# A graph layer with a 16-expert mixture on one core: the edge network's first product and its bias, from 64-row to 128-row products

**Trace summary.** One profiled execution on the slowest core, in us unless ns is written; L12 is line 12 of the kernel. 1 busy time (PEld: TensorE's weight loads), 2 busy tenths in 40 slices (PEclk: granted clock), 3 DMA queues, 4 the chain that ended last, 5 costly groups with the idle time before them and its releaser, 6 DMA issues.

```text
span 1237.9 us, 24322 instructions
## 1 busy us (share of the span) xinstructions
PE 1123.3 (91%) x8316; PEld 994.0 (80%) x8316; DVE 757.6 (61%) x1197; ACT 661.6 (53%) x1011; POOL 840.1 (68%) x781
## 2 busy tenths in 40 slices
PE   4896799999999999999999997997459999999992
PEld 2454688888888888888888887996359999999992
DVE  7765365555555555555555552575857777777770
ACT  3452456566655555566556552442027666676661
POOL 5877657888888888888877874640246677767752
PEclk9997899999999999999999998997689999999996
DMA  7212434444444444444444430122318988898864
GB/s 228 65 43 60 116 110 122 126 127 126 128 126 126 122 124 123 128 124 128 128 124 124 124 84 2 52 94 77 102 61 224 239 226 230 230 241 228 229 144 121
DMA packets 117243, 165.20 MB, mean 133 GB/s; under 512 B 16945, under 2 KB 89702, under 8 KB 117094
## 3 DMA queue, kind: packets, MB, share of 16 engines
q1 hardware_dynamic: 85494, 95.12, 25.8%
q0 software_dynamic: 31104, 68.19, 21.5%
q10 hardware_dynamic: 560, 0.79, 0.2%
HBM read 145.55 MB, written 21.68 MB: 135 GB/s over the span
## 4 chain that ended last, share of the span: by engine, by line
PE 85%; issue 3%; POOL 3%; DVE 3%; ACT 1%; another core or an unknown queue 1%; SPq 1%; DMA 1%; DVEq 0%; POOLq 0%; PEld 0%; ACTq 0%; PEldq 0%
PE ps L1413 24%; PE ps L1424 15%; PE ps L1581 15%; PE ps L1593 7%; PE ps L1399 7%; PE ps L1408 3%; PE ps L1468 3%; PE ps L1340 2%; PE ps L1485 2%; PE ps L1476 1%; PE ps L1568 1%; PE ps L1499 1%; PE ps L1349 1%; PE ps L1333 1%
## 5 line engine op out<-in xcount | busy, mean ns | idle before, releaser
L1413 PE MATMUL ps<-fr 128*128 128x256 f32 x2352 | 309.8, 288 | 3.3 <-issue 3.2
L1413 PEld LDWEIGHTS ps<-fr 128*128 128x128 f32 x2352 | 288.8, 191 | 29.1 <-issue 28.7
L588 POOL DMA_INDIRECT big<-xn_rows,srcs x200 | 249.4, 1247 | 70.3 <-issue 61.4
L588 POOL DMA_INDIRECT hgx<-xn_rows,srcs x192 | 239.3, 1246 | 65.6 <-issue 57.9
L1082 DVE TENSOR_TENSOR fr<-h1f,fr 128x1024 fp32r<-128x1024 f32 x98 | 121.0, 1234 | 265.7 <-issue 224.2
L733 ACT ACTIVATE h1f<-ps,b 128x512 f32<-128x512 f32 x196 | 124.3, 684 | 256.9 <-PE ps L1399 232.0
L1424 PEld LDWEIGHTS ps<-oh,big 128*128 128x128 f32 x1568 | 182.7, 192 | 35.9 <-issue 34.0
L1424 PE MATMUL ps<-oh,big 128*128 128x96 f32 x1568 | 198.4, 280 | 1.4 <-DVE big L1103 1.4
L1581 PE MATMUL ps<-fr 128*128 128x256 f32 x1536 | 192.0, 285 | 2.7 <-issue 1.4
L1581 PEld LDWEIGHTS ps<-fr 128*128 128x128 f32 x1536 | 188.6, 194 | 3.3 <-issue 1.8
L1278 DVE TENSOR_TENSOR fr<-big,fr 128x1024 fp32r<-128x1024 f32 x96 | 117.4, 1223 | 30.0 <-ACT fr L843 24.1
(11 more groups left out here) (196 smaller groups left out, 1394.4 us busy)
## 6 DMA issues: line engine op xcount, KB each, us to landing
big<-in_w SPq DMA_DIRECT2D x128, 256.0 KB
rbf<-in_rbf SPq DMA_DIRECT2D x196, 128.0 KB
big<-in_w SPq DMA_DIRECT2D x32, 512.0 KB
xn_rows<-xn SPq DMA_DIRECT2D x38, 128.0 KB, 1.7
big<-xn_rows,srcs POOLq DMA_INDIRECT x200
out<-out_rows SPq DMA_DIRECT2D x1, 3125.0 KB, 12.7
hgx<-xn_rows,srcs POOLq DMA_INDIRECT x192
out_rows<-x_nodes SPq DMA_DIRECT2D x3, 768.0 KB, 3.7
```

Of the source, the lines that this page charges most:

```text
L588: pool.indirect_dma_start(hg[i % HB][:, s, :], None, xn_d[:, :], bass.IndirectOffsetOnAxis(srcs[:, col:col + 1], 0))\
L1413: last = mm(ps[:, 2 + 4 * p + s // 2, (s % 2) * D:(s % 2 + 1) * D], h1s[p][a][:, c, s * P:(s + 1) * P], W2s[b][:, c, :], start=False, stop ...
```

**Old kernel.**

- time, median of 3 (lowest to highest): 1237.28 us (1236.6 to 1240.32)
- the profiled execution: its time, its span: 1239.72 us, 1237.9 us
- TensorE products, weight loads: busy: 1123.3 us (91%), 994.0 us (80%)
- VectorE, ScalarE, GpSimd: busy: 757.6 us (61%), 661.6 us (53%), 840.1 us (68%)
- between 200 and 700 us: TensorE, VectorE, ScalarE, GpSimd busy: 500.00, 291.50, 294.95, 401.35 of 500 us; granted clock 1.00
- chain of waits that ended last: TensorE, issue: 85%, 3% of the span
- the same by line: L1413, L1424, L1399, L1408: 24%, 15%, 7%, 3%

**Task.**

```python
xn = layernorm(x)                                     # 3125 nodes x 256
gate = sigmoid(silu(rbf @ W1 + b1) @ W2 + b2)         # 50000 edges: rbf has 64 features, W1 is 64 x 256, W2 256 x 256
aggr = segment_sum(gate * xn[src], dst)               # messages summed by target node; dst is sorted
gnn  = xn + silu(concat([xn, aggr]) @ U1 + c1) @ U2 + c2
x = x + gnn + mix(xn)                                 # mix: a linear attention of 4 heads
x = x + ffn(layernorm(x))                             # 16 experts, the 2 best of each node, hidden size 512
```

**Change tried.** The features are stored stacked twice by the host, so that one DMA of 128 partitions a group replaces two of 64. After ScalarE's copy to fp32r in all 128 partitions, VectorE overwrites partitions 64 to 127 with the low parts. One tile then holds the high parts above the low parts, and each product contracts over all 128 rows: against the high part of W1 (standing twice) and against its low part, two products for each of the two banks, four in place of six, and low x low is now part of the sum. The bias, of high and low part in the two halves of the partitions, is added in the same way by products of 128 rows, two as before.

```diff
--- before.py
+++ after.py
@@ -175,7 +175,7 @@
 
         fr = sb("fr", [P, 12 * 1024 + 128], f32r)
         h1s = [[part(fr, EG * DC * (2 * i + k), DC, EG) for k in range(2)] for i in range(2)]
-        rbs = [[part(fr, (4096, 10752)[k] + EG * i, EG) for k in range(2)] for i in range(2)]
+        rbs = [part(fr, 4096 + EG * i, EG) for i in range(2)]
         b2r = part(fr, 11776, 2 * D)
         pick = part(fr, 12288, P)
         W1s = [part(fr, 5120 + D * k, D) for k in range(2)]
@@ -405,9 +405,7 @@
             def edges(n0, h0):
                 def load(i, j, p):
                     sp.wait_ge(s_rlo, n0 + i + 1)
-                    for half in range(2):
-                        sp.dma_start(rbf[p][half * RB:(half + 1) * RB, :],
-                                     rbf_d[ds(i, 1), :, :].rearrange("a r e -> (a r) e")).then_inc(s_rbf[p], 16)
+                    sp.dma_start(rbf[p][:, :], rbf_d[ds(i, 1), :, :].rearrange("a r e -> (a r) e")).then_inc(s_rbf[p], 16)
                 in_pairs(sp, NG, load)
             sp.wait_ge(s_flag, 1)
             edges(0, 0)
@@ -722,9 +720,9 @@
             act.wait_ge(s_sq, NT + 2)
             def edges(n0, h0):
                 def rbf_high(i, j, p):
-                    act.wait_ge(s_rbf[p], (h0 + j + 1) * 32)
+                    act.wait_ge(s_rbf[p], (h0 + j + 1) * 16)
                     act.wait_ge(s_w1, (n0 + i) * 2 + 2)
-                    act.copy(rbs[p][0], rbf[p][:, :]).then_inc(s_rhi, 1)
+                    act.copy(rbs[p], rbf[p][:, :]).then_inc(s_rhi, 1)
 
                 def silu(i, p):
                     act.wait_ge(s_hlo, n0 + i + 1)
@@ -1027,9 +1025,9 @@
                     dve.tensor_copy(flag[:, :], ps[:, 7, 0:1]).then_inc(s_flag, 1)
                 if t == NT + 3:
                     dve.wait_ge(s_whi, 3)
-                    link(dve.tensor_reduce(v_p[:, 0:1], ident[:, :].rearrange("p (a b) -> p a b", b=32)[:, :, 0], X, ALU.add))
+                    link(dve.tensor_reduce(v_p[:, 0:1], ident[:, :].rearrange("p (a b) -> p a b", b=RB)[:, :, 0], X, ALU.add))
                     dve.tensor_copy(pick, v_p[:, 0:1].to_broadcast([P, P]))
-                    for q in (slice(32, 64), slice(96, P)):
+                    for q in (slice(RB, P),):
                         dve.tensor_tensor(b2r[q, :], b2bc[q, :, :].rearrange("p s d -> p (s d)"), b2r[q, :].bitcast(f32),
                                           ALU.subtract)
                     dve.tensor_tensor(W1s[1], W1[:, :], W1s[0].bitcast(f32), ALU.subtract)
@@ -1075,7 +1073,9 @@
             def edges(n0, w0, w_n, base, rel_t, mix=(nothing, nothing, nothing)):
                 def rbf_low(i, p):
                     dve.wait_ge(s_rhi, n0 + i + 1)
-                    dve.tensor_tensor(rbs[p][1], rbf[p][:, :], rbs[p][0].bitcast(f32), ALU.subtract).then_inc(s_rlo, 1)
+                    q = slice(RB, P)
+                    dve.tensor_tensor(rbs[p][q, :], rbf[p][q, :], rbs[p][q, :].bitcast(f32), ALU.subtract)\
+                        .then_inc(s_rlo, 1)
 
                 def h1_low(i, p):
                     dve.wait_ge(s_hhi, n0 + i + 1)
@@ -1393,19 +1393,15 @@
                 def up(i, p):
                     pe.wait_ge(s_rlo, n0 + i + 3)
                     pe.wait_ge(s_silu, (n0 + i) * 2 + 4)
-                    for a, b in PARTS:
-                        for m in range(DC):
-                            q = slice(m * RB, (m + 1) * RB)
-                            last = mm(ps[:, m, :], W1s[b][q, m * P:(m + 1) * P], rbs[p][a][q, :],
-                                      start=(a, b) == PARTS[0], stop=(a, b) == PARTS[-1])
-                            if (a, b) == PARTS[-1]:
-                                last.then_inc(s_w1, 1)
+                    for m in range(DC):
+                        for k in range(2):
+                            last = mm(ps[:, m, :], W1s[k][:, m * P:(m + 1) * P], rbs[p], start=k == 0, stop=k == 1)
+                        last.then_inc(s_w1, 1)
 
                 def gates(i, p):
                     pe.wait_ge(s_th, n0 + i + 1)
                     for b in range(2):
-                        q = slice(b * RB, (b + 1) * RB)
-                        mm(ps[:, 2 + 4 * p + b, :], pick[q, :], b2r[q, :], start=True, stop=False)
+                        mm(ps[:, 2 + 4 * p + b, :], pick, b2r, start=True, stop=False)
                     pe.wait_ge(s_hlo, n0 + i + 2)
                     for s in range(ET):
                         for c in range(DC):
@@ -1634,7 +1630,7 @@
         "src": edge_columns(src, 0),
         "dst": edge_columns(dst, FAR),
         "first": np.asarray(dst)[::EG].reshape(1, NG),
-        "rbf": rbf.reshape(NG, EG, RB).transpose(0, 2, 1),
+        "rbf": np.tile(rbf.reshape(NG, EG, RB).transpose(0, 2, 1), (1, P // RB, 1)),
         "W1": L0_gnn_W1, "b1": np.asarray(L0_gnn_b1).reshape(DC, P).T, "W2": L0_gnn_W2, "b2": L0_gnn_b2,
         "U1": L0_gnn_U1, "c1": np.asarray(L0_gnn_c1).reshape(DC, P).T, "U2": L0_gnn_U2, "c2": L0_gnn_c2,
         "wq": L0_mix_wq,
```

**Forecast.** TensorE was taken to set the pace at 6.34 us a group. Streaming counted as a draw, and switches saved 0.38 us a group, times 97 about 37 us, giving 1201 us, range 1191 to 1217.

**Effect.** Run time went down by 1.8%.

| | kernel before | changed kernel |
|---|---|---|
| median (lowest to highest) of 10 runs each | 1241.01 us (1236.6 to 1244.61) | 1218.18 us (1208.41 to 1225.49) |
| ratio, 95% interval | | 0.9817 [0.9781, 0.9853] |
| the same two kernels timed again, later | 1242.42 us (1236.64 to 1246.37) | 1263.51 us (1257.91 to 1266.77) |
| ratio, 95% interval | | 1.0152 [1.0105, 1.0200] |

The first comparison is the one that the prediction was made for: 23 us faster, one microsecond outside the range. The second belongs to the result as well: the same code, on another occasion, was 21 us slower than the kernel before. On which chip the first comparison ran is not on record, so whether the chip or the occasion makes the difference is not shown.

A forecast was written before the change was run, and what follows sets the result against it.

The forecast's parts named there:

- TensorE's four lines are the path: Steady edge stage: TensorE has no idle time, and its four lines alone make the chain, 6.34 us a group.
- The gain is in the switches: Between 64- and 128-row products the next weight load is not hidden; scatter and hidden x W2 save 0.38 us a group.
- Streaming is a draw: Features' and bias products: six full-height streams at 0.22 us take 1.32 us, equal to 0.89 + 0.43 before.
- GpSimd's slack will shrink along: GpSimd's four gathers fill the period, but some are stretched (1.93 us) while VectorE works; that slack was expected to shrink.
- The rival that the gathers would hold the time near 1235 us: Edge stage: GpSimd's gathers do not shrink and the time stays near 1235 us; chance of within 0.3%: 0.06.
- The strongest way to slower: Full-height 512-column products at 0.43 us each, 0.88 us a group more, about 1322 us; chance of slower: 0.03.

**Why the prediction was right in its direction and wrong in its size.**

The outcome has one gain and one loss. The gain: TensorE sets the pace of the edge stage, and giving up the change between 64-row and 128-row products shortened a group of edges from 6.34 to 6.04 us, about 29 us over 97 groups. The loss: at the shorter period GpSimd's gathers of the source rows make TensorE pause, with nothing in the profile that it waits for. That took back some 6 us in the comparison (1241.01 to 1218.18 us, ratio 0.9817), and more than the whole gain on another occasion (1242.42 to 1263.51 us, ratio 1.0152). With the gathers left out the changed kernel took 1202 us, with as many bytes moved by SyncE 1199 us, both with a period of 6.04 us throughout.

The forecast was 1201 us, a saving of 37 us. Two of its steps failed; neither alone would have led out of the range, which ended at 1217, but both together did. The price of a product of 512 columns was too low: the period saved 29 us and not 37, about 8 of the 17 us between 1201 and 1218. And the gathers' effect on TensorE was put at nothing: of the 29 us the comparison shows 23, about 6 more. The last 3 us are the kernel before, whose median was 1237.28 us when the forecast was made and 1241.01 in the comparison. That the 6 us are pauses is read from one traced execution, and not from the ten runs themselves.

"Excess" below is the sum by which the intervals between the starts of the features' products, from the sixth on, exceed the period.

- **"TensorE's four lines are the path" was right.** The period of a group is the sum of its four lines of products (features, bias, hidden x W2, scatter) before and after, and the pauses lengthened the stage by their sum.
- **"The gain is in the switches" was right, and of the forecast size.** Forecast were savings of 0.20 us on scatter and 0.18 on hidden x W2; measured were 1.96 to 1.76 and 3.06 to 2.87 us. Putting only the bias back to 64 rows brought hidden x W2 back to 3.07 us and the period to 6.19. The Trainium skill, "TensorEngine Tiling (Array Packing)", section Key Properties, says that changing the tiling mode drains TensorE; the trace agrees in that the line behind each stay at 64 rows took about 0.20 us longer.
- **"Streaming is a draw" was mis-sized; in the comparison this is the larger miss.** The four features' products and the two of the bias were to take as long as the 64-row pairs, 1.32 us. I shaded the bound of 0.24 us for a product of 512 columns, which doubling the measured 0.12 us of 256 columns gives, to 0.22, and no row stood behind that. It took 0.93 / 4 = 0.233 us in the features' products and 0.49 / 2 = 0.245 in the bias, just over the bound: 1.42 us for six. The net is 0.30 us a group instead of 0.38, some 8 us of the 17 by which the forecast of 1201 missed.
- **"GpSimd's slack will shrink along" looked for the danger in the wrong place; over all runs this is the costlier miss.** I asked whether the gathers would still fit into the shorter period. They did: GpSimd waited for VectorE's messages, VectorE not for rows. I did not ask what they do to TensorE. In the trace of the changed kernel the excess is 19.5 us, against 4.8 before; on the other occasion it is 56.0 us. Without gathers it is zero in both kernels. The rival that the gathers would hold the time near 1235 us had the right engine, but by another road: no gather came too late.
- **What was ruled out as the cause of the pauses:** the single load of 256 KB (two loads: 1267 us; no loads: 1257 us, with 45.1 us of excess, against 1264 and 56.0 us with them on the same chip), the supply of TensorE's instructions (as a loop, with one instruction packet instead of 35 in the stage: 1264 us), the amount of DMA traffic (SyncE moving rows at 132 GB/s: no pauses), and the clock (the granted clock was 1.00 in four of the six pauses of over 1 us; in the other two it fell to 0.50 behind the gaps and added about 1.7 us each; on the other occasion there were six such stretches, by the same estimate about 10 of the 56.0 us). The pace seems to matter: on one chip the excess was 6.1 us at 6.34 us a group, 7.4 at 6.19 and about 50 at 6.04.
- **The strongest way to slower did not come.** A product of 512 columns in fp32r took 0.23 us, not the 0.43 of the plain f32 projection. The slower outcome of the other occasion came by another road.
- **Still open:** by what part of GpSimd's gathers TensorE is held up, whether it is the period or the stop at each switch that lets a kernel with a period 0.15 us longer escape nearly wholly, and why the occasions differ (excess 19.5 and 56.0 us for the same code). The moves of rows by SyncE also took the rows in order; a random choice of rows without GpSimd was not tried, so it is not shown that GpSimd's issue and not the choice of rows brings the pauses. The Trainium skill, "DMA: Bandwidth & Descriptors", section SWDGE vs HWDGE vs iDMA, says that DMAs issued from GpSimd have their descriptors written by it into rings in SBUF, and that SyncE's never touch this path; the runs agree in that there were no pauses when SyncE moved the rows, but no run here shows that the rings are the place.

**What to carry to other kernels.**

Where rows allow it, keep neighbouring products in one shape: here a short detour into 64-row products cost about 0.20 us at its exit, more than pairing two bias products saved (0.06 us). Price a new instruction by scaling the measured one and leave it unshaded. When an engine that sets the pace is made faster, look also for what runs beside it and touches nothing of its data, and compare on more than one occasion: here the same edit was 1.8% faster on one and 1.5% slower on another, and the gathers, which cost the old pace 0.3%, decided it.

**What the runs showed of the hardware.**

TensorE's reports, the semaphore updates by which the other engines learn that products are done, can be late while TensorE runs on. In the usual case ScalarE's silu starts 0.73 us after the start of the features' products; timeline of the changed kernel:

```profile
486.14 1.09 PE L1398 MATMUL ps<-fr 128*128 128x512 f32 x4
486.87 1.27 ACT L731 ACTIVATE h1f<-ps,b 128x512 f32<-128x512 f32 x2 [2.21 <-PE ps L1398]
```

In the changed kernel with TensorE's loop, one group reads:

```profile
487.05 1.09 PE L1398 MATMUL ps<-fr 128*128 128x512 f32 x4
487.99 1.92 PE L1420 MATMUL ps<-oh,big 128*128 128x96 f32 x16
489.15 1.26 ACT L731 ACTIVATE h1f<-ps,b 128x512 f32<-128x512 f32 x2 [3.58 <-PE ps L1398]
```

The silu starts 2.10 us after the start of the products that it waits for, while scatter, issued behind them, runs on. The semaphore updates in the trace agree: the last of hidden x W2 and both of the features' products, which in the run without gathers are spread over 0.93 us, arrive within 0.09 us of each other at 489.0 to 489.1 us. The delay goes with the gathers: with them left out, and with the rows moved by SyncE, the silu starts 0.73 us behind the start of the features' products in every one of the 92 groups from the seventh on, while in the changed kernel run again it starts over 0.1 us later than that in 48 of them and over 1 us later in 28. Whether these late reports and the pauses have one cause, and where the delay arises, is not shown.
